# A graph network kernel on one core: eight slots for scaled rows of resident groups, and a last stage that alternates DRAM and resident groups

## The edit

- `scale`: a resident group has eight slots for its results (`s_o` and the pages of `s_x`) and eight store semaphores; a group from DRAM keeps four. The copy of a group's `DINV` columns into `scl` is gone, and with it the wait for it; the scaling instructions read `DINV` at a register offset. The loops are unrolled by eight.
- `final`: the order is that of `Turn`. Turns 0 to 87 alternate: even ones take a group from DRAM, odd ones a resident one; turns 88 to 97 take the last ten resident groups. YT tiles and outputs have eight slots, the HT tiles four (one for every second turn), the BatchNorm results four. SyncE issues a store 14 turns behind the loads (9 before).
- The first four turns' loads wait for the GRU's groups from DRAM (`c_sqs` at 44) in place of all groups (98), the later ones also for the GRU's attention (`c_sgs` at 98).
- Store and load semaphores are shared between stages: `s_st[4:8]` with `o_iny`, and `o_st` with `n_mst`; waits add what the earlier stage counted.

```diff
@@ -119,6 +119,23 @@
         return self.i * (16 * n * (self.unroll // k)) + 16 * n * (self.c // k)
+class Turn(Group):
+    def __init__(self, i, c):
+        super().__init__(i, c, unroll=8)
+        self.turn = self.index
+        self.kept = self.turn >= 2 * FREE or c % 2 == 1 if self.fixed else c % 2 == 1
+        if self.fixed and self.turn >= 2 * FREE:
+            self.index = self.turn
+        else:
+            self.index = i * 4 + c // 2 + (FREE if self.kept else 0)
+    def fetched(self):
+        return Group(self.i, self.c // 2, unroll=4)
 def groups_of_slot(u, k):
     return len(range(u, NG, k))
...
@@ -165,6 +182,26 @@
             step(at(i, u, True))
     for t in range(last * unroll, NG + lag):
         step(at(t // unroll, t % unroll))
+def run_turns(eng, step, lag):
+    def at(i, u):
+        def turn_of(stage_lag):
+            t = Turn(i, u - stage_lag) if not isinstance(i, int) else Turn(*divmod(i * 8 + u - stage_lag, 8))
+            return None if t.fixed and not 0 <= t.turn < NG else t
+        return turn_of
+    first, last = -(-(lag + 8) // 8), 2 * FREE // 8
+    for t in range(first * 8):
+        step(at(t // 8, t % 8))
+    with eng.Fori(first, last) as i:
+        for u in range(8):
+            step(at(i, u))
+    for t in range(last * 8, NG + lag):
+        step(at(t // 8, t % 8))
 def build_gnn(nc, x, xT, src, dst, w1, b1, w2, b2, wmsg, bmsg, watt, batt, wih, bih, whh, bhh, gamma, beta, out):
...
@@ -353,13 +389,15 @@
             return [[next(left)[:, 0:GN] for _ in range(n)] for n in counts]
         s_x, s_o = names(4, 4)
+        s_all = s_o + s_x
         a_x, a_xb, a_t, a_T, a_h0, a_h1, a_g, a_r, a_xt, a_dq = names(4, 4, 2, 2, 2, 2, 4, 4, 2, 2)
         n_r, n_z, n_T, n_h = names(4, 4, 4, 4)
         n_m = pages[18:26]
         AD_ALL = DSQ
         c_y, c_ad, c_h, c_hn, c_a, c_r, c_z, c_t, (c_sq,) = names(4, 4, 4, 4, 2, 2, 2, 2, 1)
         c_sg = pages[25:27]
-        o_h, o_y, o_t, o_o = names(4, 4, 4, 4)
+        o_t, y_late, o_h, y_soon, o_o = names(4, 4, 4, 4, 8)
+        o_y = y_soon + y_late
         loaded = sem("loaded")
...
@@ -397,14 +435,14 @@
-        x_in, s_st = sems("x_in", 4), sems("s_st", 4)
-        s_dd, s_done, s_half, kept_in = sem("s_dd"), sem("s_done"), sem("s_half"), sem("kept_in")
+        x_in, s_st = sems("x_in", 4), sems("s_st", 4) + sems("sst_oiny", 4)
+        s_done, s_half, kept_in = sem("s_done"), sem("s_half"), sem("kept_in")
         landed = sems("landed", 4)
         a_st = sems("a_st", 4)
         a_oh, a_agg, a_xbs, a_own, a_trc, a_hid, a_relu, a_out, a_gs, a_rs = (
             sem("a_" + k) for k in "oh agg xb own trc hid relu out g r".split())
         a_xin, dq_st = sems("a_xin", 2), sem("dq_st")
-        n_in, n_yst, n_mst = sems("n_in", 4), sems("n_yst", 4), sems("n_mst", 8)
+        n_in, n_yst, n_mst = sems("n_in", 4), sems("n_yst", 4), sems("mst_ost", 8)
         n_oh, n_agg, n_zz, n_s6, n_sd, n_dq, n_var, n_root, n_rs, n_yy, n_tr, n_trc, n_mm, n_mc, n_adt, n_ad, n_hn, n_hk = (
             sem("n_" + k) for k in "oh agg zz s6 sd dq var root rs yy tr trc mm mc adt ad hn hk".split())
         h_st, ad_st = sems("h_st", 4), sem("ad_st")
...
@@ -412,13 +450,40 @@
         c_sgs, c_oh, c_agg, c_aT, c_pr, c_pz, c_pi, c_rs, c_zs, c_t1, c_t2, c_ns, c_ds, c_zd, c_hh, c_sqs = (
             sem("c_" + k) for k in "sg oh agg aT pr pz pi rs zs t1 t2 ns d zd hh sqs".split())
         bn_v, bn_r, bn_ok = sem("bn_v"), sem("bn_r"), sem("bn_ok")
-        o_iny, o_st = sems("o_iny", 4), sems("o_st", 4)
+        o_iny, o_st = sems("o_iny", 4) + s_st[4:], n_mst
         o_q, o_tr, o_s6, o_sd, o_dq, o_var, o_root, o_rs, o_oo = (sem("o_" + k) for k in "q tr s6 sd dq var root rs oo".split())
         W_LOADS = 15
         CONSTS = 15
         ROUND = 16 * FREE // 4
+        def scaled_in(g):
+            return s_all[g.slot(8) if g.kept else g.slot(4)]
+        def scaled_st(g):
+            return s_st[g.slot(8) if g.kept else g.slot(4)]
+        def scaled_freed(g):
+            first = FREE + (g.slot(8) - FREE) % 8
+            return g.i * 16 - 16 * (first // 8) + (ROUND if g.slot(8) < 4 else 0) if g.kept else g.dma_freed(4)
+        def scaled_stored(k):
+            return 16 * len(range(FREE + (k - FREE) % 8, NG, 8))
+        def wait_scaled_stored(eng):
+            for k in range(8):
+                eng.wait_ge(s_st[k], (ROUND if k < 4 else 0) + scaled_stored(k))
+        def messages_stored(k):
+            return 16 * len(range(k, NG, 8))
         def general_clear(sp, n, table, width, stored):
...
@@ -539,16 +604,15 @@
                     wait(sp, s_done, g.freed(4))
                     sp.dma_start(s_x[k], group_of_table(x, g)).then_inc(x_in[k], 16)
                 if g := group_of(3):
-                    k = g.slot(4)
                     done, half = in_register(sp, g.done()), in_register(sp, g.done() - FREE)
                     wait(sp, s_done, done)
                     if g.kept:
                         wait(sp, s_half, half)
-                    sp.dma_start(group_of_table(XP, g), s_o[k]).then_inc(s_st[k], 16)
-            run_pass(sp, scale, 3)
+                    sp.dma_start(group_of_table(XP, g), scaled_in(g)).then_inc(scaled_st(g), 16)
+            run_pass(sp, scale, 3, unroll=8)
             sp.wait_ge(ready, 1)
-            general_clear(sp, 0, SUM, D, lambda: wait_all_dmas(sp, s_st))
+            general_clear(sp, 0, SUM, D, lambda: wait_scaled_stored(sp))
             sp.wait_ge(dq_st, 16 * len(AD_CHUNKS))
...
@@ -625,23 +689,25 @@
             run_pass(sp, gru, 7)
             wait_all_dmas(sp, h_st, 2, FREE)
-            sp.wait_ge(c_sqs, NG)
-            def final(group_of):
-                if g := group_of(0):
-                    k = g.slot(4)
-                    wait(sp, o_tr, g.freed(4))
+            sp.wait_ge(c_sqs, FREE)
+            def final(turn_of):
+                if g := turn_of(0):
+                    k = g.slot(8)
+                    if g.fixed and g.turn == 4:
+                        sp.wait_ge(c_sgs, NG)
+                    wait(sp, o_tr, g.freed(8))
                     if not g.kept:
-                        wait(sp, o_q, g.freed(4))
-                        sp.dma_start(o_h[k], group_of_table(HT, g)).then_inc(h_in[k], 16)
+                        sp.dma_start(o_h[k // 2], group_of_table(HT, g)).then_inc(h_in[k // 2], 16)
                     sp.dma_start(o_y[k], group_of_table(YT, g)).then_inc(o_iny[k], 16)
-                if g := group_of(9):
-                    k = g.slot(4)
+                if g := turn_of(14):
+                    k = g.slot(8)
                     wait(sp, o_oo, g.done())
                     sp.dma_start(group_of_table(out, g), o_o[k]).then_inc(o_st[k], 16)
-            run_pass(sp, final, 9, unroll=8)
-            wait_all_dmas(sp, o_st)
+            run_turns(sp, final, 14)
+            for k in range(8):
+                sp.wait_ge(o_st[k], 2 * messages_stored(k))
         @block.gpsimd
...
@@ -732,13 +798,13 @@
             gathers(2, mt_rows, SUMM, summ_rows, DM, c_agg, norm_rows_stored)
             pool.wait_ge(bn_ok, 2)
-            for index in range(NG):
-                g = Group(index // 8, index % 8, unroll=8)
-                k = g.slot(4)
+            for turn in range(NG):
+                g = Turn(turn // 8, turn % 8)
                 if not g.kept:
-                    wait(pool, h_in[k], g.dma(4) + ROUND)
+                    h = o_h[g.slot(8) // 2]
+                    wait(pool, h_in[g.slot(8) // 2], g.fetched().dma(4) + ROUND)
                 wait(pool, o_tr, g.freed(4))
-                nc.gpsimd.tensor_scalar(o_t[k], kept(g) if g.kept else o_h[k], bn[:, 5:6], bn[:, 6:7],
+                nc.gpsimd.tensor_scalar(o_t[g.slot(4)], kept(g) if g.kept else h, bn[:, 5:6], bn[:, 6:7],
                                         ALU.mult, ALU.add).then_inc(o_q, 1)
...
@@ -761,26 +827,22 @@
             def scale(group_of):
                 if g := group_of(0):
-                    k = g.slot(4)
                     if g.fixed and g.index == U - 1:
                         act.wait_ge(run_steps, 1)
                         nc.scalar.activation(win_q[0:NG], win_deg[0:NG], ACT.Sqrt).then_inc(run_steps, 1)
-                    wait(act, s_done, g.freed(4))
-                    if g.kept:
-                        wait(act, s_half, g.freed(4) - FREE)
-                    nc.scalar.activation(scl[k][:], DINV[:, bass.ds(g.index * J, J)], ACT.Copy).then_inc(s_dd, 1)
                     if not g.kept:
-                        wait(act, x_in[k], g.dma(4))
-                    wait(act, s_st[k], g.dma_freed(4))
-                    wait(act, s_dd, g.done())
+                        wait(act, x_in[g.slot(4)], g.dma(4))
+                    elif g.fixed and g.index == FREE:
+                        wait(act, s_done, FREE)
+                    wait(act, scaled_st(g), scaled_freed(g))
                     for j in range(3 if g.kept else 0, J):
```

(71 more changed lines are left out.)

## The computation

```python
# layer 0: two graph convolutions
deg = segment_sum(ones, dst) + 1; dinv = rsqrt(deg)
conv(h, W, b) = segment_sum((h @ W)[src] * dinv[src] * dinv[dst], dst) + (h @ W) * dinv**2 + b
x = layernorm(x + conv(relu(conv(x, W1, b1)), W2, b2))
# layer 1: attention messages, a GRU cell, BatchNorm over all nodes
att = sigmoid(x[src] @ Wa + x[dst] @ Wb + b_att)
agg = segment_sum((x[src] @ W_msg + b_msg) * att, dst)
h_new = GRU(agg, x)                       # gates r, z, n from W_ih and W_hh
y = gamma * (h_new - mean(h_new)) * rsqrt(var(h_new) + 1e-5) + beta
out = layernorm(x + y)
```

## Baseline

| what | value |
|---|---|
| time, median of 3 runs | 1756.09 us (1754.35 to 1758.73) |
| profiled execution: its own time, its span | 1759.59 us, 1757.5 us |
| busy in the span: PE, DVE, ACT, POOL | 84%, 80%, 68%, 60% |
| DMA traffic, mean rate | 433.97 MB, 247 GB/s |
| chain that ended last: PE, POOL, DMA, issue | 61%, 11%, 11%, 6% |
| PE's transposes in the last stage (L1465, x784): busy, idle before | 119.0 us, 62.2 us, of it 57.2 us for YT loads |
| ACT's LayerNorm writes (L901, x392): busy, idle before | 144.3 us, 22.2 us |
| YT loads (x196), 256 KB each, median to landing | 3.4 us |

### Its profile

How to read it: one execution, slowest core, us unless ns; L and a number is a source line. 1 busy time by engine, 2 the same in 40 slices (tenths; PEclk the granted TensorE clock), 3 DMA queues, 4 the chain that set the end, 5 groups by cost and what they waited for, 6 DMA issues and landing times.

```text
span 1757.5 us, 35422 instructions
## 1 busy us (share of the span) xinstructions
PE 1473.8 (84%) x7678; PEld 1042.8 (59%) x7678; DVE 1398.1 (80%) x4668; ACT 1196.8 (68%) x3010; POOL 1053.4 (60%) x1014
## 2 busy tenths in 40 slices
PE   6300699999999958899999959999999999976765
PEld 3200477777777747778787845555555555545554
DVE  7817699999999858888888826888888888877786
ACT  6786355555555527777776746777777777757898
POOL 5000677777777547777777735666666666614442
PEclk9755799999999979999999979999999999988898
DMA  8798799998888738898776747777754444439998
GB/s 262 264 342 308 241 328 331 329 317 271 270 269 270 262 118 274 298 313 300 250 235 224 242 152 222 233 226 232 228 167 130 127 128 127 132 99 384 374 324 277
DMA packets 246942, 433.97 MB, mean 247 GB/s; under 512 B 41831, under 2 KB 44108, under 8 KB 246848
## 3 DMA queue, kind: packets, MB, share of 16 engines
q1 hardware_dynamic: 218160, 393.40, 65.8%
q0 software_dynamic: 28688, 39.54, 9.4%
HBM read 274.13 MB, written 178.01 MB: 257 GB/s over the span
## 4 chain that ended last, share of the span: by engine, by line
PE 61%; POOL 11%; DMA 11%; issue 6%; DVE 6%; ACT 4%; SPq 1%; DVEq 0%; ACTq 0%; POOLq 0%
POOL gath L695 10%; PE bank L1379 10%; PE bank L1371 10%; PE bank L1363 5%; PE bank L1431 5%; PE bank L1433 5%; PE bank L1445 5%; PE bank L1435 5%; PE bank L1438 5%; PE bank L1437 5%; DMA page<-YT 3%; PE bank L1396 3%; DMA gath<-G,ROWI 3%; ACT page L901 2%; DMA page<-in_x 2%
## 5 line engine op out<-in xcount | busy, mean ns | idle before, releaser
L695 POOL DMA_INDIRECT gath<-MT,ROWI x294 | 325.1, 1106 | 199.7 <-PE bank L1445 115.6
L695 POOL DMA_INDIRECT gath<-XP,ROWI x294 | 332.1, 1130 | 171.7 <-issue 88.7
L695 POOL DMA_INDIRECT gath<-G,ROWI x294 | 294.4, 1001 | 116.9 <-issue 83.8
L791 ACT ACTIVATE page<-bank,b_sb 128x512 f32<-128x512 f32 x196 | 124.0, 684 | 152.7 <-PE bank L1371 152.7
L1379 PEld LDWEIGHTS bank<-w_sb,page 128*128 128x128 f32 x1568 | 190.3, 192 | 46.4 <-issue 46.4
L1396 PE MATMUL bank<-gath,onehot 128*128 128x128 f32 x1176 | 161.0, 288 | 47.3 <-DMA gath<-G,ROWI 44.7
L1379 PE MATMUL bank<-w_sb,page 128*128 128x128 f32 x1568 | 190.7, 275 | 0.0
L1371 PE MATMUL bank<-page,w_sb 128*128 128x512 f32 x392 | 185.8, 597 | 0.0
L1363 PE MATMUL bank<-onehot,gath 128*128 128x170 f32 (+1 forms) x588 | 104.1, 314 | 94.9 <-DMA gath<-XP,ROWI 94.9
L1396 PEld LDWEIGHTS bank<-gath,onehot 128*128 128x128 f32 x1176 | 144.3, 198 | 51.2 <-issue 39.0
L1465 PE MATMUL bank<-ident,page 128*128 128x128 f32 x784 | 119.0, 304 | 62.2 <-DMA page<-YT 57.2
(11 more groups left out here) (224 smaller groups left out, 3292.7 us busy)
## 6 DMA issues: line engine op xcount, KB each, us to landing
page<-YT SPq DMA_DIRECT2D x196, 256.0 KB, 3.4
MT<-page SPq DMA_DIRECT2D x98, 260.0 KB, 3.3
XP<-page SPq DMA_DIRECT2D x98, 256.0 KB, 2.5
page<-in_xT SPq DMA_DIRECT2D x98, 256.0 KB
page<-DQ SPq DMA_DIRECT2D x98, 256.0 KB
G<-page SPq DMA_DIRECT2D x98, 256.0 KB
OWN<-page SPq DMA_DIRECT2D x98, 256.0 KB
page<-OWN SPq DMA_DIRECT2D x98, 256.0 KB
```

The costliest lines, as they stand in the source:

```text
L695: nc.gpsimd.indirect_dma_start(gath[k][:, w, 0:width], None, rows, bass.IndirectOffsetOnAxis(ap=ROWI[:, at:at + 1], axis=0), bounds_check= ...
L791: last = nc.scalar.activation(rows[k], bank[2 + 2 * k + h][:], ACT.Relu, bias=b1_sb[:, h:h + 1])
```

## Expected

The prediction took the first gather's wait for the last scaled row and the last stage, limited by DMA queues and ACT, to set the end: 1756 - 10 (last stage) - 2 (scaling) = 1744 us, range 1735 to 1752 us.

## Measured

Faster: a run takes 1.4% less time than it did.

The changed kernel takes 1734.47 us (median; 1732.61 to 1735.44) beside 1756.09 us for the kernel before (median of three; a fourth run of it, 1910.51 us, fell in the slower state and is left out). The recorded ratio is 0.9861, 95% interval 0.9847 to 0.9876. The two medians are 22 us apart, the ratio means 24 us (two later series of the kernel before had medians of 1757.77 and 1758.84 us); 12 us were forecast, and the time lies just under the range. The profiled execution took 1732.61 us, its span is 1730.7 us.

A forecast was written before the change was run, and what follows sets the result against it.

The forecast's parts named there:

- two halves with different limits: Last stage before: DRAM groups fill the queues at 382 GB/s until 1660 us, then ACT is busy 88.53 of 97.5 us.
- 163 us by the bytes: Last stage: its 62.1 MB moved at 382 GB/s throughout take 163 us, against 183.5 us now.
- 163 us by ScalarE: Last stage: ACT's 151.3 us of work, after 8.8 us until its first write, plus about 2.5 us for a last store.
- both limits then lie together, so neither will be filled; I take half, 10 us: Last stage: of about 20 us at most to be had, 10 us taken, helped by deeper slots and earlier first loads.
- The forecast was 2 us, out of at most 6 at 344 GB/s: Scaling, 131 to 182 us: stores at 344 GB/s instead of 302 would save 6 us; 2 us taken.
- The feared cost of the register offsets: Scaling: DVE's three tiles, with one more register offset each, were to keep part of the 6 us; no separate size.
- The slower rival: Last stage: reads and writes mixed eight deep stay within 320 GB/s, stage 194 us, time about 1765 us; chance of slower 0.05.

## Looking back

### Why the time fell by twice what was forecast

**The main cause.** The last stage became 19.1 us shorter (183.7 to 164.6 us in the profiled executions) because its loads run eight groups ahead of TensorE and its stores 14 turns behind the loads, in place of four and nine. Shown by taking it away: with the loads four ahead and the stores nine behind, and all the rest of the change kept, the kernel takes 1745.5 us, 11 us more; with outputs four deep as well, 1748.5 us, 14 us more. The scaling gave less, for a like reason: eight store slots in place of four. With four of them put back alone, the kernel took 1740.2 us, 5.7 us more.

The loads' lead and the stores' lag were not taken apart. SyncE issues both in order, so a store that waits for ScalarE also holds back the loads behind it. Its waits in the last stage, in the kernel with both taken back:

```profile
SPq L706 <- ACT page L963: 34.8, 50, 2.5
...
SPq L701 <- PE bank L1527: 9.9, 11, 2.1
SPq L702 <- PE bank L1527: 2.1, 4, 0.8
```

It waited longer for outputs to store (34.8 us; 25.1 us in the changed kernel) than for TensorE to free a slot (9.9 and 2.1 us).

**The last stage: the mechanism was named wrongly.** The prediction saw two halves with different limits, the queues for groups from DRAM and ScalarE for resident ones, and expected the gain from alternating them, with the deeper slots as a help. With the old order kept and eight slots for loads and outputs, the kernel took 1734.1 us, just what the change takes. With the new order and four slots it took 1748.5 us, and the last stage 181.2 us for 183.7, the earlier first loads included. So the order is worth at most some 2 us in the traces at either depth, and nothing in the times at eight deep (1734.1 for 1734.5 us).

The two limits were nearly there. The kernel before, with groups from DRAM and with resident ones:

```profile
1600.00:1655.00 55.00, 35.10 (x225) 27.80 (x225) 36.58 (x209) 44.59 (x128) 21.35 (x28) 0.90 1.05 403
1660.00:1740.00 80.00, 55.03 (x391) 44.73 (x389) 69.19 (x367) 73.49 (x219) 37.90 (x50) 0.96 0.94 315
```

In the first half the queues moved 403 GB/s already with four slots. In the second ScalarE was busy 73.49 of 80 us, 92%; with the same order and deeper slots it was 82.55 of 83 us. What the slots do stands in the chain of waits of the kernel before (start us, us, what), which the prediction did not use:

```profile
1578.78 0.33 SPq L636
...
1579.15 5.25 DMA page<-YT
...
1584.45 1.65 PE bank L1465 x8
...
1586.11 0.33 SPq L636
...
1586.48 4.21 DMA page<-YT
...
1590.74 1.11 PE bank L1465 x8
```

```profile
1650.23 0.33 SPq L636
...
1650.60 6.31 DMA page<-YT
...
1656.95 1.11 PE bank L1465 x8
...
1658.30 0.69 DVE gath L1263 x3
```

This is a loop through a slot: TensorE frees it, SyncE issues the loads, the tile lands after 4 to 6 us, TensorE reads it. The first turn of the loop takes 7.33 us (1578.78 to 1586.11), the next 5.74 us, the last with groups from DRAM 7.83 us, and four groups pass in each. TensorE was through the 44 groups from DRAM in 84.3 us, 1.9 us each. But such a group is three transfers of 262 KB, and at 403 GB/s they take 1.95 us by themselves: the landing time holds queueing, and in this half the loop cannot be told from a full queue. From 1658 us on the chain runs mostly over VectorE's statistics and ScalarE's writes, and only now and then through the loop, at 1.6 us per group. So neither half was held by the slots alone.

In the kernel with the old order and eight slots, TensorE was through the groups from DRAM after 74.1 us in place of 84.3, and the rest of the stage took 92.6 us in place of 99.4. The queues stayed at 404 GB/s for 35 us after TensorE's switch to resident groups, with ScalarE busy all that time. So eight slots seem to carry transfers out of the half where the queues are full, by loading ahead and storing later, into the half that has room; that would also be why the order adds almost nothing. It fits the traces, but no run was made to test it.

With the new order and four slots the queues moved only 357 and 385 GB/s and ScalarE was busy 84% and 92% (two windows of 50 us), so alternating alone lost the first half's full queue. From 1580 to 1720 us, in that kernel and then in the changed one (issues, KB, median us to landing):

```profile
page<-YT SPq DMA_DIRECT2D x80, 256.0 KB, 4.7
```

```profile
page<-YT SPq DMA_DIRECT2D x81, 256.0 KB, 9.0
```

Each load takes twice as long with eight slots, and yet the queues move 405 GB/s in place of 357 to 385: the work waits in the queue and no longer at the slot.

**The last stage: the size.** The forecast had 163 us by the bytes and 163 us by ScalarE, and the stage took 164.6 us. The step that failed was "both limits then lie together, so neither will be filled; I take half, 10 us". From 1600 to 1700 us the queues moved 405 GB/s and ScalarE was busy 96% at once. The bytes' bound even had room, since its 382 GB/s was the mean of a stretch: at 405 GB/s the 62.1 MB take 153 us. Nor was ScalarE the only engine near its limit. The chain of the changed kernel runs over VectorE, to which the prediction gave no price; from 1640 to 1650 us, for example:

```profile
by line: DVE gath L1325 55.5%; issue 15.5%; DVE p_d L1341 14.2%; DVEq L153 3.9%; DVE p_r L1335 3.4%; DVE p_d L1345 2.7%; DVE p_v L1343 2.5%; DVE p_s L1342 2.4%; DVE p_v L1353 1.6%; DVE p_m L1349 1.6%
```

VectorE was busy 92.89 of the 100 us. That the time came so near to ScalarE's bound is therefore in part luck.

**The scaling: mis-sized.** The forecast was 2 us, out of at most 6 at 344 GB/s; measured were 8.5 us to the first gather. The 344 GB/s came from a stretch of loads and stores and was taken as the queues' limit, since its share was 0.98. The changed kernel's stores moved 378 GB/s:

```profile
134.00:170.00 36.00, 0.00 (x0) 0.00 (x0) 33.17 (x162) 20.75 (x54) 0.00 (x0) 0.50 1.00 378
```

The waits for store slots looked small (10.5 us on ScalarE, 5.2 us on VectorE) since each lasted under 1 us; but the 44.3 us over 54 groups were 0.82 us per group, four of which are 3.3 us, about the time in which a slot is written (VectorE's three tiles, 0.85 us) and its store issued (0.33 us) and landed (2.0 us, median from 131 to 182 us). With four slots and the small copy gone, the resident part took 42.7 us; with eight and the copy back, 35.0 us; with eight and no copy, 34.6 us. ScalarE's waits did not shrink with eight slots (12.9 us), but VectorE's, with three tiles of four, are gone, and it is busy 33.17 of 36 us. The feared cost of the register offsets was nil: VectorE's mean stayed at 282 ns.

**The slower rival** (eight deep moves no more than 320 GB/s) did not come: 405 GB/s for 100 us.

The Trainium skill's page "SBUF — State Buffer", section "The DMA setup-cost knee", says that each transfer carries about 2 us that do not shrink with its size, most of it the confirmation of the last byte, and gives 224 GB/s for a 256 KiB transfer. The traces lie near that floor: the shortest landings of 256 KB are 2.0 us for the stores and 2.5 us for the YT loads, the transfer itself included. By the page's 224 GB/s one transfer at a time stays far under the 405 GB/s measured here, so several have to be under way; how many are enough only the runs here told.

Nothing is known of the step between: six slots were not tried, nor the old order four deep with the early loads.

### What to carry to other kernels

Before calling a half-filled stage limited by its busiest engine, look in the chain for a loop through a buffer (free, issue, landing, use). That its time divided by the number of slots agrees with the time per tile does not yet show that slots are short, since landing times grow with the queue: put the bytes per tile beside it, at the highest rate that any stretch shows. Then change the number of slots alone, and the order alone, since here the two together hid which of them gave the gain. ScalarE's bound was met within about 1% while the DMA moved 405 GB/s, so halving the possible gain was too cautious here. Short waits that come for every tile can be a loop, too, however small their sum.

### What was not expected of the hardware

Loads and stores mixed, 256 KB each, moved a steady 405 GB/s at a share of 1.05 for 100 us, while the mix in the scaling's first part, with four slots, stays at 345 GB/s at a share of 0.99. The Trainium skill's page "DMA: Bandwidth & Descriptors", section "Specifications", gives 435 GB/s as the ceiling of the fabric and about 358 GB/s as a core's limit at the memory; the trace is above the second and below the first. A share near 1 did not show that the queues moved all they can: it was 1.00 at 357 GB/s in the last stage with four slots and the new order, and 1.05 at 405 GB/s. TensorE's granted clock, 0.86 and 0.92 on the mean in the two halves of the last stage before, was 1.00, its upper level of 2.4 GHz, from 1600 to 1700 us with its loads ahead; the stage's time did not hang on it there, as TensorE waited for ScalarE.
